# Attention inside a fused audio-tower layer: the order of two TensorE products within a unit

## The edit

TensorE's loop issues the same instructions with the same waits, but `scores(i + 1)` now stands behind `values(i - 1)` instead of ahead of it. The orders of the other engines are as they were.

```diff
             def group(g, first, last):
                 for i in range(UNITS):
                     ahead = i + 4
-                    if i + 1 < UNITS:
-                        scores(g, i + 1, True)
-                    elif not last:
-                        scores(g + 1, 0, True)
 ...
                     if i > 0:
                         values(g, i - 1)
                     elif not first:
                         values(g - 1, UNITS - 1)
+                    if i + 1 < UNITS:
+                        scores(g, i + 1, True)
+                    elif not last:
+                        scores(g + 1, 0, True)
                     if i == UNITS - 4 and not last:
                         transpose_z(g + 1, 1)
                     transpose_p(g, i)
```

## The program it belongs to

```python
h = gelu(x[:, 1:] @ W1 + x[:, :1] @ W2 + b)
# attention, on layernorm(h): 16 heads of 64
sim  = einsum('bhid,bhjd->bhij', q, k) * DIM_HEAD ** -0.5
attn = exp(sim - max) / (sum + 1e-10)          # softmax over keys
h = h + einsum('bhij,bhjd->bhid', attn, v) @ Wo.T + bo
# experts, on layernorm(h): best 2 of 8, and a shared gated one
h = h + routed + shared
```

## Where the time went without the edit

| what | value |
|---|---|
| time, median of three runs | 1151.12 us |
| the profiled execution: its time, its span | 1152.23 us, 1150.4 us |
| busy: PE, DVE, ACT, POOL | 92%, 67%, 60%, 47% |
| from 80 to 470 us: busy PE, DVE, ACT, POOL | 379.98, 305.98, 277.90, 199.01 of 390 us |
| granted TensorE clock in that stretch | 1.00 |
| one maxima (L1291), one exponential (L1050), its sum's read | 682, 477, 209 ns |
| one GpSimd scaling: L1714, L1716 | 1089, 929 ns |
| chain that ended last: PE, DVE, POOL, issue, ACT | 69%, 11%, 6%, 4%, 3% |

### Profiler output for the unedited kernel

How to read it: one execution, slowest core, us unless ns; L and a number is a source line. 1 busy time by engine, 2 the same in 40 slices (tenths; PEclk the granted TensorE clock), 3 DMA queues, 4 the chain that set the end, 5 groups by cost and what they waited for, 6 DMA issues and landing times.

```text
span 1150.4 us, 24204 instructions
## 1 busy us (share of the span) xinstructions
PE 1058.4 (92%) x8010; PEld 883.1 (77%) x8011; DVE 776.0 (67%) x2092; ACT 690.9 (60%) x2145; POOL 544.1 (47%) x592
## 2 busy tenths in 40 slices
PE   6969999999999999999999999999979779899982
PEld 5857878778777877877887787787758668898972
DVE  3757766785786678578667857857754955565667
ACT  4647856774776677477567747757765324454551
POOL 0025434554645455454644636454353627544463
PEclk9989999999999999999999999999999989999996
DMA  8110000000001000000100000010026323344466
GB/s 256 56 43 2 1 1 19 1 15 25 19 2 39 19 1 20 20 19 1 38 20 1 25 15 20 1 38 20 1 102 220 87 71 116 112 133 125 116 251 224
DMA packets 46627, 66.08 MB, mean 57 GB/s; under 512 B 7993, under 2 KB 39609, under 8 KB 45497
## 3 DMA queue, kind: packets, MB, share of 16 engines
q1 hardware_dynamic: 39720, 46.73, 13.1%
q0 software_dynamic: 6528, 17.97, 4.4%
q10 hardware_dynamic: 272, 0.00, 0.0%
HBM read 36.22 MB, written 28.46 MB: 56 GB/s over the span
## 4 chain that ended last, share of the span: by engine, by line
PE 69%; DVE 11%; POOL 6%; issue 4%; ACT 3%; another core or an unknown queue 1%; DVEq 0%; ACTq 0%; POOLq 0%
PE pT_ps L735 10%; PE o_ps L748 8%; PE proj_ps L70 8%; PE proj_ps L68 8%; PE proj_ps L69 8%; PE s_ps L721 8%; POOL prob L1714 3%; POOL prob L1716 2%; PE s_ps L68 2%; PE s_ps L70 2%; PE s_ps L69 2%; PE v_ps L68 2%; PE v_ps L69 2%; PE v_ps L70 2%; PE pT_ps L988 2%
## 5 line engine op out<-in xcount | busy, mean ns | idle before, releaser
L1050 ACT ACTIVATE prob<-s_ps,nmax 128x255 f32<-128x255 f32 x512 | 238.7, 477 | 210.8 <-DVE nmax L1291 209.7
L1714 POOL TENSOR_SCALAR prob<-prob,rinv 128x255 f32<-128x255 f32 x128 | 139.4, 1089 | 379.7 <-DVE rinv L1309 377.7
L1291 DVE TENSOR_REDUCE nmax<-s_ps 128x2 f32<-128x510 f32 x256 | 166.2, 682 | 37.1 <-PE s_ps L721 35.6
L735 PEld LDWEIGHTS pT_ps<-ident,prob 128*128 128x128 f32 x1024 | 110.0, 141 | 61.1 <-issue 48.4
L735 PE MATMUL pT_ps<-ident,prob 128*128 128x128 f32 x1024 | 146.6, 282 | 6.8 <-POOL prob L1716 5.1
L1316 DVE COPY probT<-pT_ps 128x512 f32<-128x512 f32 x128 | 88.5, 691 | 79.5 <-PE pT_ps L735 79.5
L748 PE MATMUL o_ps<-probT,v 128*64 128x256 f32 x1024 | 139.0, 392 | 1.2 <-DVE oT_lo L1322 1.2
L721 PE MATMUL s_ps<-qk_space 64*128 64x256 f32 x1536 | 125.1, 295 | 5.1 <-ACT prob L1050 4.4
L1716 POOL TENSOR_SCALAR prob<-prob,rinv 128x255 f32<-128x255 f32 x128 | 118.9, 929 | 0.0
L721 PEld LDWEIGHTS s_ps<-qk_space 64*128 64x128 f32 x1536 | 98.9, 185 | 24.4 <-issue 12.2
L1050 ACT ACTIVATION_READ_ACCUMULATOR prob<-s_ps,nmax 128x1 f32 x512 | 106.9, 209 | 0.0
(11 more groups left out here) (270 smaller groups left out, 2794.3 us busy)
## 6 DMA issues: line engine op xcount, KB each, us to landing
xg<-expert_in_rows SPq DMA_DIRECT2D x72, 130.0 KB
back<-expert_out_rows SPq DMA_DIRECT2D x8, 1024.0 KB, 8.3
xin<-in_x_dram SPq DMA_DIRECT2D x8, 512.0 KB, 4.9
z_rows<-z SPq DMA_DIRECT2D x8, 512.0 KB, 3.2
z<-z_rows SPq DMA_DIRECT2D x8, 512.0 KB, 5.1
expert_in_rows<-bo_row SPq DMA_DIRECT2D x16, 128.0 KB
raw_up<-in_L_ffn_w_dram SPq DMA_DIRECT2D x8, 256.0 KB, 5.4
raw_down<-in_L_ffn_w_dram SPq DMA_DIRECT2D x8, 256.0 KB, 6.4
```

The costliest lines, as they stand in the source:

```text
L735: m = pe.transpose(pT_ps[h][:, o:o + P], prob[u_par(i)][:, h, qt, kt * P:(kt + 1) * P], ident[:])
L1050: m = act.activation(prob[u_par(i)][:, h, qt, 1:N], s_ps[h][:, qt * N + 1:(qt + 1) * N], ACT.Exp, bias=nmax[u_par(i)][:, n:n + 1], accum_o ...
L1291: dve.tensor_reduce(nmax[u_par(i)][:, 2 * h:2 * h + 2], s_ps[h][:].rearrange("p (q k) -> p q k", q=2)[:, :, 1:N], AX_X, ALU.max, negate=Tr ...
L1714: pool.tensor_scalar(prob[k][:, 0, 1, 1:N], prob[k][:, 0, 1, 1:N], rinv[k][:, 1:2], None, ALU.mult).then_inc(s_nA1, 1)
```

## Timing with the edit

New time over old: 1.0523, so slower.

The changed kernel took 1212.38 us (median of eight runs, 1208.09 to 1213.9) against 1151.09 us: ratio 1.0523, 95% interval 1.0508 to 1.0539. It is 61 us slower. The forecast was 1172 us.

The account below looks back on a forecast made before the run. TensorE was taken as the attention's bound, 5.05 us a plain unit; later GpSimd scaling adds 25 us, some 4 us come back, net about 21 us: 1172 us, range 1154 to 1189, slower at 0.83.

Parts of the forecast that it names:

- what it moves is the start of the chain scores, maxima, exponentials, sums, GpSimd scaling, transposes of i+1: Attention stage: the change delays this chain's start by the 1.01 us values product, and the chain has little slack.
- fills the place ahead of: TensorE's order: the 1.01 us values product takes the place ahead of the scores of unit i+1, which come later.
- That the transposes start where they did: TensorE: the transposes of unit i keep their start while the scores of unit i+1 come 1.01 us later.
- The maxima did slip against the transposes as forecast: VectorE: maxima, 0.84 us ahead of the transposes before, start only when the transposes begin, about 0.93 us later.
- The stalls by GpSimd's scaling: Second half of the transposes: about 0.3 to 0.5 us of delay reach the scaling in units with extra VectorE work.
- the 0.4 us forecast: Attention units with VectorE router work or layernorm statistics: estimated cost of the later scaling, 0.4 us each.
- the prediction counted nine: Attention groups: about nine of the 16 units of a group pay 0.4 us each, over seven groups with a router.
- the prediction's sum had 25 us added: Whole attention: nine units a group at 0.4 us, over seven groups with a router, add 25 us.
- some 0.3 us: Kernel before, unit read: the next unit's second half of the transposes starts at 492.81, some 0.3 us late.
- That VectorE's idle time absorbs part: VectorE: its 0.70 us wait ahead of the copy of the transposed probabilities absorbs part of the 0.93 us delay.
- That units lengthened by TensorE's router products pay little: Attention units that TensorE's own router or output products lengthen pay little for the later scores; no size given.
- The ways back: TensorE: some 4 us come back where scores wait for exponentials or values for their bank.

## Afterwards

### Why the prediction was wrong

**The main cause.** The new order makes TensorE start each unit with the product that needs ScalarE's copy of the transposed probabilities, and ScalarE makes that copy only behind the exponentials of the next unit's scores. With the scores behind the values, this is a closed loop inside one unit: values 1.01 us, scores and the start of the maxima 1.01, the first maxima 0.79, four exponentials and one other copy 2.07, the copy and the way back to TensorE 0.87, each from start to start, together 5.75 us. TensorE's own work in a plain unit is 5.05 us. Of the 6.11 us that the 14 middle units of the third group grew, 4.13 lie in the ten units that ran at the loop's length. Where the product was let off that wait (for the head whose copy ScalarE makes, it read the copy of the unit before), the changed kernel fell from 1212.38 to 1179.89 us; the same edit in the old order changed nothing (1152.37 us, ratio 0.9996, 0.9982 to 1.0010).

**The step that failed** was "what it moves is the start of the chain scores, maxima, exponentials, sums, GpSimd scaling, transposes of i+1". That is one of two chains that hang on the scores. The other runs through ScalarE's order, exponentials and then the copy, and it ends at the values, which the change had put ahead of the next scores. The prediction took the values product as work that "fills the place ahead of" the scores, and did not ask when the engine that delivers its data gets to them. In the kernel before, the copy ended 1.46 us ahead of its product (517.84 and 519.30), so no wait showed: a profile lists the waits that occur, not those that a new order makes. The price could still be read there. The product now starts 0.90 us earlier, as it no longer stands behind the scores (518.40 to 519.30), and the copy comes 1.01 us later, as the scores stand behind the product: 1.91 us out of a slack of 1.46. The 0.45 us that are missing and the 0.25 us from the copy's end to the product (555.92 to 556.17) are the 0.70 us that a plain unit grew, 5.05 to 5.75 us.

**That the transposes start where they did.** This fell with it. The maxima did slip against the transposes as forecast: they started 0.84 us ahead of them and now start 0.10 us behind (552.44 and 552.34). But the transposes moved as well. TensorE now waits ahead of the values (0.52 and 0.64 us in two units of the trace), so everything behind starts later too, its waits for GpSimd's second scaling fell from 17.2 to 8.0 us, and the later scaling is hidden: with the second scaling cut to one column the changed kernel still took 1211.07 us.

**The stalls by GpSimd's scaling.** The mechanism exists, but it is the smaller limit. With the product let off its wait for the copy, units with extra VectorE work ran 5.52 us for 5.04 (unit 2) and 5.94 for 5.51 (unit 9), near the 0.4 us forecast. But in the third group only these two paid it, where the prediction counted nine. Cutting the second scaling then gave 10.5 us (1179.89 to 1169.36), some 3.6 of them for stalls in units 13 and 14 that the kernel before had too, where the prediction's sum had 25 us added. It also read the one stall of the kernel before as some 0.3 us: from the start of eight transposes to the next product 0.85 us pass without a stall (486.91 to 487.76), and there 1.26 passed (491.96 to 493.22), so the stall was 0.41 us.

**That VectorE's idle time absorbs part.** VectorE's idle time ahead of its own copy of the transposed probabilities fell from 79.5 to 5.7 us in all, as the prediction had it for the one unit read; it bought nothing, since the other head's copy, on ScalarE, came last (its end at 555.92 us, VectorE's at 554.32). There was more idle time than the table of the profile before says: from 80 to 470 us VectorE was busy for 277.90 us and ScalarE for 264.08 of the 390; the 305.98 that stand there for VectorE are TensorE's weight loads.

**That units lengthened by TensorE's router products pay little.** Wrong. Units 4 and 5 went from 5.48 and 6.45 to 6.10 and 7.06 us, and letting the product off its wait for the copy did not bring them back. VectorE does the first maxima before it reads the router's bank, the maxima wait for the later scores, and the next projection waits for the bank. With that read put first, on top of the other two cuts (the product let off, the second scaling of one column), the two units were at 5.48 and 6.43 us again and the kernel at 1162.12 us.

**The ways back.** The forecast took off 4 us for earlier values and scores that no longer wait for exponentials. The waits of the scores for exponentials, 4.4 us in three places before, are gone from the changed kernel. But of the 14 middle units of the third group only unit 3 got shorter, 5.91 to 5.75 us: its stall at GpSimd's scaling is gone, and TensorE's work there, router transposes included, fits into the time that the loop takes anyway.

In ratios to before, the parts taken away one after the other left 5.23%, 2.39% (copy not awaited), 1.47% (and the second scaling short) and 0.75% (and the router's bank read first). The last 0.75% is not settled: TensorE's waits for two later results of VectorE grew in that run, in units 10 and 12 (2.3 to 5.6 us and 9.4 to 13.2 us in total), and no run took them away. It is also a net figure, as the cut scaling takes away stalls that the kernel before had.

### What to carry to other kernels

Before moving a product on one engine, list for each of its operands which engine delivers it and what stands ahead of that delivery in that engine's order; if something there hangs on the work that the move pushes behind the product, the move has closed a loop, and the loop's length against the bottleneck engine's work in one turn gives the price. A wait that is absent from the profile has a slack that can be read (here 1.46 us), and a reordering spends it (here 1.91 us) in places that no list of waits shows. When several chains are made later at once, removing the shorter one alone changes nothing: 1211.07 against 1212.38 us.

### What the runs showed of the hardware

ScalarE kept to its order even where a later instruction had long been ready: the transposes of a unit ended at 553.43 us, the four exponentials of the next unit and one other copy held ScalarE from 553.23 on, and the copy of those transposes started at 555.30. The Trainium skill, page "TensorE: Matmul & The Clock Gate", section "Architectural detail: the array is 16× 32×32, not 1× 128×128", says that ScalarE and VectorE work through their queues strictly in order. This trace agrees for ScalarE, by those 1.87 us. VectorE did the same where the product was let off its wait and the second scaling cut to one column: ScalarE's part of the router's data was there at 503.42 us, VectorE stood idle for 1.29 us until the scores came, and it read the router's data only at 504.88, behind the maxima.

The granted clock of TensorE was 1.00 from 90 to 900 us of the changed kernel, as in the attention before, although TensorE waited in most units; the clock has no part in the loss there. It did take part where ScalarE's copy was moved ahead of the exponentials (1203.21 us): in unit 12 TensorE stood idle for 1.96 us, and from 466 to 469 us the granted clock was 0.50, the lower of its two levels. At the same place in the changed kernel it had been idle for 1.34 us, and the clock stayed at 1.00.
